# A decoder kernel whose narrow attentions multiply by values in zeroed columns, with row sums on VectorE and scaling on GpSimd

## The edit

The narrow attentions now normalise their probabilities before the transposes, as the wide one does: VectorE sums and inverts the rows, GpSimd scales them. Values stand in a buffer of one 40-column slot for each head, 8 columns of values and 32 of zeros. Each output is 32 products (4 heads of a group, 4 groups, 2 sequences) of 64x32 weights with 64 columns; the four heads of a group accumulate into the same 32 partitions, each adding zeros outside its own 8. The result is already turned, so the division and the fold are gone. In the first stage the scores of the two sequences go to two banks, and the products use the four quarters of the array in turn; all eight head pairs are one block, and the mask is applied by sequence. The layer norm there multiplies by gamma before it waits for the reciprocal deviation. The identity has a buffer of its own. The order of the steps is changed in both stages on every engine.

```diff
-    for g in range(PAIRS):
-        w = slice(g * 2 * BLOCK, (g + 1) * 2 * BLOCK)
-        mm = pe.matmul(b.bank[0][:, w], b.pT[:, g * P:(g + 1) * P], b.blocks[:, w], start=True, stop=True)
+    for h in range(4):
+        for r in range(4):
+            for seq in range(2):
+                keys, at = slice(seq * SEQ, (seq + 1) * SEQ), 4 * STRIDE * r + 32 * h
+                mm = pe.matmul(b.bank[seq][32 * r:32 * r + 32, 0:SEQ], b.values[keys, at:at + 32],
+                               b.pT[keys, (4 * r + h) * SEQ:(4 * r + h + 1) * SEQ], start=(h == 0), stop=(h == 3))
     mm.then_inc(sems.o_ps, 1)
...
-def own_outputs(dve, link, b, run, sems):
...
-def folded_outputs(pe, k, b, run, sems):
...
 def keep_outputs(act, b, run, sems):
-    act.wait_ge(sems.oT_ps, run.n)
-    act.activation(b.oT, b.bank[1][:, 0:P], ACT.Copy).then_inc(sems.oT_done, 1)
+    act.wait_ge(sems.o_ps, run.n)
+    for seq in range(2):
+        ins = act.activation(b.oT[:, seq * SEQ:(seq + 1) * SEQ], b.bank[seq][:, 0:SEQ], ACT.Copy)
+    ins.then_inc(sems.oT_done, 1)
...
+    def c_scaled(C_):
+        pool.wait_ge(s.E.rsum_done, C_.n)
+        scaled(pool, n, n.s, s.E)
+
+    def s_scaled(S_):
+        pool.wait_ge(s.D.rsum_done, S_.n)
+        scaled(pool, d, d.s, s.D)
...
-    def s_own(S_):
-        own_outputs(dve, link, d, S_, s.D)
+    def s_sums(S_):
+        row_sum(dve, link, d, d.s, S_, s.D).then_inc(s.D.rsum_done, 1)
...
-    def c_own(C_):
-        own_outputs(dve, link, n, C_, s.E)
+    def c_sums(C_):
+        row_sum(dve, link, n, n.s, C_, s.E).then_inc(s.E.rsum_done, 1)
...
-    def q_scores(Q_, half):
...
+    def q_scores(Q_):
+        pe.wait_ge(s.qkT_done, 4 * Q_.n)
+        for m in range(PAIRS):
             for seq in range(2):
                 for h in range(2):
                     rows, toks = slice(h * 64, h * 64 + 64), slice(m * P + seq * SEQ, m * P + seq * SEQ + SEQ)
-                    at = m % 4 * P + seq * SEQ
-                    mm = pe.matmul(q.bank[HALF_BANKS[half]][rows, at:at + SEQ], q.qkT[rows, toks],
+                    at = (h ^ seq) * 64
+                    mm = pe.matmul(q.bank[HALF_BANKS[seq]][at:at + 64, m * SEQ:(m + 1) * SEQ], q.qkT[rows, toks],
                                    q.qkT[rows, 1024 + toks.start:1024 + toks.stop], start=True, stop=True)
         mm.then_inc(s.s_ps, 1)
...
     def p_residual(P_):
-        link(normed(dve, p, P_, p.y, p.bank[1][:, 0:P], s.rstd_a))
-        link(dve.tensor_tensor(p.y, p.y, k.gamma[:, :], ALU.mult))
-        link(dve.tensor_tensor(p.y, p.y, P_.tile(k.x_all), ALU.add))
+        link(dve.scalar_tensor_tensor(p.y, p.bank[1][:, 0:P], p.mv[:, 0:1], k.gamma[:, :], ALU.subtract, ALU.mult))
+        dve.wait_ge(s.rstd_a, P_.n)
+        link(dve.scalar_tensor_tensor(p.y, p.y, p.rstd, P_.tile(k.x_all), ALU.mult, ALU.add))
         ln_stats(dve, link, p, p.y, s.var_b)
...
# order of the last stage on TensorE, after
+    if at[14]: m_shared_outputs(at[14])
+    if at[12]: c_turn(at[12])
+    if at[13]: e_hidden(at[13], 1)
+    if at[10]: s_turn(at[10])
+    if at[12]: c_outputs(at[12])
+    if at[10]: s_outputs(at[10])
+    if at[13]: e_weights_turned(at[13])
+    if at[12]: c_projected(at[12])
+    if at[10]: s_projected(at[10])
...
+    if at[9]: s_scores(at[9], 0)
+    if at[9]: s_scores(at[9], 1)
+    if at[14]: m_outputs(at[14], 1)
+    if at[14]: m_outputs(at[14], 2)
+    if at[10]: f_outputs(at[10])
+    if at[14]: m_outputs(at[14], 3)
+    if at[12]: e_shared(at[12])
+    if at[12]: e_hidden(at[12], 0)
```

More of the change, by code:

```diff
@@ L91, in shape_tables @@
     put("steps", 4.0 ** (RADIX_STEPS - 1) * np.arange(1, 4)[None])
-    fold = np.tile(np.eye(SEQ, dtype=np.float32), (2, 1))
-    return t, fold
+    return t, np.eye(P, dtype=np.float32)
 class Carver:
@@ L138, in cut, with decoder_kernel @@
     return ap.rearrange("p (a n) -> p a n", n=n)
-def decoder_kernel(nc, A, tables, fold_table, out):
+def decoder_kernel(nc, A, tables, identity, out):
     ctx = ExitStack()
@@ L148, in decoder_kernel @@
         k = Buffers()
-        (k.ident, k.causal, k.cos0, k.sin0, k.nsin0, k.cos1, k.sin1, k.nsin1, k.own_head,
-         k.head_mask, k.pair_mask, k.seq_mask, k.same_expert, k.earlier_chunk, k.slot0, k.iota, k.minus_half, k.cap, k.steps) = [table[:, a:b] for a, b in TABLE.values()]
-        k.A, k.tables, k.fold_table, k.table = A, tables, fold_table, table
+        (k.causal, k.cos0, k.sin0, k.nsin0, k.cos1, k.sin1, k.nsin1, k.own_head,
+         k.head_mask, k.pair_mask, k.same_expert, k.earlier_chunk, k.slot0, k.iota, k.minus_half, k.cap, k.steps) = [table[:, a:b] for a, b in TABLE.values()]
+        k.A, k.tables, k.identity, k.table = A, tables, identity, table
+        k.ident = sb("ident", P)[:, :]
         k.ctx_all = sb("ctx_all", TILES * D)
@@ L394 @@
 AHEAD = 3
-BLOCK = 2 * HD1 + 1
+STRIDE = 40
 class Run:
@@ L530, in c_rstd @@
         rstd(pool, k, b, C_, s.var_c, s.rstd_c)
[L532 to L538, removed]
+    if at[4]: c_rstd(at[4])
+    if at[0]: q_rotated(at[0], 0)
+    if at[0]: q_rotated(at[0], 1)
+    if at[0]: q_rotated(at[0], 2)
+    if at[2]: p_rstd_a(at[2])
+    if at[2]: p_rstd_b(at[2])
+    if at[0]: q_rotated(at[0], 3)
 def first_tensor(pe, k, s, gs, B, at):
@@ L571, in q_turned_back @@
         mm.then_inc(s.qkT_ps, 1)
-    def q_scores(Q_, half):
-        if not half:
-            pe.wait_ge(s.qkT_done, 4 * Q_.n)
-        for m in range(4 * half, 4 * half + 4):
+    def q_scores(Q_):
+        pe.wait_ge(s.qkT_done, 4 * Q_.n)
+        for m in range(PAIRS):
             for seq in range(2):
@@ L655, in g_logits @@
         pe.matmul(g.bank[:, 0:E0], g.x2T, k.gate_w[:, :], start=True, stop=True).then_inc(gs.lg_ps, 1)
[L657 to L683, removed]
+    if at[14]: c_outputs(at[14])
+    if at[11]: q_values(at[11], 1)
+    if at[11]: q_turned_back(at[11], 1)
+    if at[13]: c_context(at[13])
+    if at[11]: q_turned_back(at[11], 2)
+    if at[11]: q_turned_back(at[11], 3)
+    if at[13]: c_keys_values(at[13])
+    if at[11]: q_scores(at[11])
+    if at[10]: q_turned(at[10])
+    if at[14]: g_turned(at[14])
+    if at[13]: c_turned(at[13])
+    if at[10]: q_queries_keys(at[10], 0)
+    if at[13]: c_queries(at[13])
+    if at[10]: q_queries_keys(at[10], 1)
+    if at[13]: c_scores(at[13])
+    if at[12]: p_turn(at[12], 0)
+    if at[12]: p_turn(at[12], 1)
+    if at[10]: q_queries_keys(at[10], 2)
+    if at[12]: p_outputs(at[12])
+    if at[10]: q_queries_keys(at[10], 3)
+    if at[12]: p_first(at[12])
+    if at[13]: c_turn(at[13])
+    if at[12]: p_second(at[12])
+    if at[14]: g_logits(at[14])
+    if at[10]: q_values(at[10], 0)
+    if at[10]: q_turned_back(at[10], 0)
 def first_scalar(act, k, s, gs, B, at):
@@ L755, in g_exp @@
         act.activation(g.pr, gate_logits(k, G_), ACT.Exp, bias=g.gmx, accum_out=g.gsum).then_inc(gs.gate_exp, 1)
[L757 to L765, removed]
     if at[9]: g_turned(at[9])
-    if at[5]: q_turned(at[5])
-    if at[8]: c_queries(at[8])
+    if at[8]: c_exp(at[8])
+    if at[7]: p_relu(at[7])
+    if at[8]: c_turn(at[8])
     if at[9]: g_exp(at[9])
[L770 to L776, removed]
-    if at[5]: q_values(at[5], 0)
+    if at[5]: q_values(at[5], 0)
+    if at[5]: q_turned_back(at[5], 0)
+    if at[5]: q_values(at[5], 1)
+    if at[5]: q_turned_back(at[5], 1)
+    if at[7]: c_context(at[7])
+    if at[5]: q_turned_back(at[5], 2)
+    if at[5]: q_turned_back(at[5], 3)
+    if at[7]: c_keys_values(at[7])
+    if at[6]: p_exp(at[6])
+    if at[4]: q_turned(at[4])
+    if at[7]: c_turned(at[7])
+    if at[7]: c_queries(at[7])
+    if at[6]: p_keep(at[6], 0)
+    if at[6]: p_keep(at[6], 1)
+    if at[6]: p_outputs(at[6], 0)
+    if at[6]: p_outputs(at[6], 1)
 def first_vector(dve, link, k, s, gs, B, at):
@@ L790, in q_rotate, with q_masked @@
         dve.tensor_tensor(rb[:, :, hh:], src[:, :, 0:hh], over(k.sin0, 8), ALU.mult).then_inc(s.rope_parts, 1)
-    def q_masked(Q_, half):
-        if Q_.u > 1 and not half:
+    def q_masked(Q_, seq):
+        if Q_.u > 1 and not seq:
             dve.wait_ge(s.pT_ps, 2 * (Q_.u - 1))
-        dve.wait_ge(s.s_ps, 2 * Q_.u + half + 1)
-        masked_scores(dve, q.s[Q_.lane], half, q.bank[HALF_BANKS[half]][:, :], float(HD0) ** -0.5,
-                      k.causal).then_inc(s.masked, 1)
+        dve.wait_ge(s.s_ps, Q_.n)
+        dst = q.s[Q_.lane].rearrange("p (m q j) -> p m q j", q=2, j=SEQ)[:, :, seq, :]
+        dve.scalar_tensor_tensor(dst, cut(q.bank[HALF_BANKS[seq]][:, :], SEQ), float(HD0) ** -0.5,
+                                 over(k.causal[:, 0:SEQ], PAIRS), ALU.mult, ALU.add).then_inc(s.masked, 1)
     def p_shift(P_):
@@ L863, in g_choice @@
         link(dve.tensor_reduce(w, g.sc, X, ALU.add))
[L865 to L887, removed]
+    if at[6]: c_residual(at[6])
+    if at[5]: p_normed(at[5])
+    if at[4]: p_shift(at[4])
+    if at[7]: g_top(at[7])
+    if at[6]: c_normed(at[6])
+    if at[4]: p_sums(at[4])
+    if at[4]: p_scaled(at[4])
```

(184 more changed lines are left out.)

57 lines of the change are left out of this document (9 added, 48 removed).

## The program it belongs to

```python
# wide attention, 16 heads of 64
dots = jnp.einsum('bhid,bhjd->bhij', q, k) * scale
attn = jax.nn.softmax(jnp.where(causal, neg, dots), axis=-1)
out = jnp.einsum('bhij,bhjd->bhid', attn, v).transpose(0, 2, 1, 3).reshape(b, n, INNER)
out = jax.nn.relu(out @ W_o1) @ W_o2
out = (out - mean) * jax.lax.rsqrt(var + 1e-05) * gamma
...
# narrow attention, 16 heads of 8
s = jnp.where(causal, jnp.einsum('bhqd,bhkd->bhqk', q, k) / math.sqrt(dh), -jnp.inf)
a = jax.nn.softmax(s, axis=-1)
o = jnp.einsum('bhqk,bhkd->bqhd', a, v).reshape(b, n, d)
x = x + o @ Wo
...
# narrow cross attention, 16 heads of 8
scores = jnp.einsum('bihd,bjhd->bhij', Q, K) * SCALE + B_struct[:, None, :, :]
out = jnp.einsum('bhij,bjhd->bihd', jax.nn.softmax(scores, axis=-1), V).reshape(Bsz, Sq, D)
return out @ Wo.T + bo
```

## The kernel as it stood

| | before |
|---|---|
| time, median of 3 runs | 1164.66 us (1155.33 to 1176.64) |
| profiled execution: its own time, span | 1161.38 us, 1159.6 us |
| granted TensorE clock, mean | 0.864 of full |
| busy over the span: PE, DVE, ACT, POOL | 909.8, 748.4, 528.1, 310.3 us |
| busy in 60 to 440 us: PE, DVE, ACT, POOL | 290.0, 308.6, 151.6, 96.5 us of 380 |
| busy in 660 to 1160 us: PE, DVE, ACT, POOL | 446.3, 325.6, 306.8, 155.3 us of 500 |
| granted clock in these stretches | 0.91 and 0.84 |

### Profiler output for the unedited kernel

The page is one execution under the profiler, slowest core; times in us unless marked ns, Lnnn a source line. Parts: engine busy times, 40 slices in busy tenths (PEclk is TensorE's granted clock), DMA queues, the critical chain, the costliest instruction groups (busy, mean ns, idle before and its releaser), DMA issues. The chain is left out here.

```text
span 1159.6 us, 20050 instructions
## 1 busy us (share of the span) xinstructions
PE 909.8 (78%) x7409; PEld 738.2 (64%) x7409; DVE 748.4 (65%) x2192; ACT 528.1 (46%) x1391; POOL 310.3 (27%) x393
## 2 busy tenths in 40 slices
PE   0798887887886535675996269899999999999997
PEld 0465555555555434675664157788888888888886
DVE  0578888888886577765112334666778787777643
ACT  0244444444443312331332134566667677767753
POOL 1323233233231000370000313333334344222210
PEclk9999999999998555697999555678989899999978
DMA  9100000000000072046111100021222222111123
GB/s 302 55 2 1 2 1 2 1 2 1 2 1 1 1 234 75 4 108 148 43 35 36 17 5 6 6 43 42 47 61 59 53 50 46 40 42 41 40 56 72
DMA packets 35461, 51.62 MB, mean 45 GB/s; under 512 B 5104, under 2 KB 25974, under 8 KB 33060
## 3 DMA queue, kind: packets, MB, share of 16 engines
q1 hardware_dynamic: 29624, 43.39, 14.8%
q0 software_dynamic: 2048, 2.78, 1.4%
q10 hardware_dynamic: 3692, 4.17, 1.2%
HBM read 42.76 MB, written 8.98 MB: 45 GB/s over the span
## 5 line engine op out<-in xcount | busy, mean ns | idle before, releaser
L435 POOL TENSOR_TENSOR work<-work,table 128x1 f32<-128x1 f32 x144 | 83.9, 586 | 295.3 <-DVE work L430 295.3
L521 POOL TENSOR_TENSOR work<-work 128x512 f32<-128x512 f32 x64 | 80.9, 1270 | 214.6 <-DVE work L790 214.6
L1779 PE MATMUL bank<-work,early 128*128 128x128 f32 x512 | 74.4, 293 | 20.6 <-ACT work L1920 20.2
L1779 PEld LDWEIGHTS bank<-work,early 128*128 128x128 f32 x512 | 68.1, 207 | 24.6 <-ACT work L1920 23.9
L554 PE MATMUL bank<-early,work 128*128 128x512 f32 x128 | 72.1, 656 | 11.1 <-DVE work L446 10.0
L1929 ACT ACTIVATE work<-bank,vec 128x128 f32<-128x128 f32 x256 | 72.0, 414 | 3.2 <-PE bank L1779 3.2
L1487 PE MATMUL bank<-work 128*128 128x34 f32 x512 | 71.3, 305 | 1.6 <-ACT work L481 1.6
L1802 PE MATMUL bank<-early,work 128*128 128x128 f32 x512 | 71.0, 286 | 1.4 <-DVE work L2073 1.4
L1487 PEld LDWEIGHTS bank<-work 128*128 128x128 f32 x512 | 69.8, 222 | 3.3 <-issue 2.3
L475 PE MATMUL bank<-table,work 128*128 128x128 f32 x384 | 55.8, 293 | 18.2 <-ACT work L1863 14.2
L1802 PEld LDWEIGHTS bank<-early,work 128*128 128x128 f32 x512 | 64.9, 200 | 3.0 <-DVE work L2073 1.6
(11 more groups left out here) (315 smaller groups left out, 2278.4 us busy)
## 6 DMA issues: line engine op xcount, KB each, us to landing
work<-cw_rows SPq DMA_DIRECT2D x32, 256.0 KB
small<-cw_rows SPq DMA_DIRECT2D x32, 256.0 KB, 4.8
work<-in_L_ffn_ew SPq DMA_DIRECT2D x2, 2048.0 KB, 11.5
x_slots<-work SPq DMA_DIRECT2D x1, 2560.0 KB, 10.3
work<-in_itok_BxS SPq DMA_DIRECT2D x10, 256.0 KB
early<-in_itok_BxS SPq DMA_DIRECT2D x10, 256.0 KB, 5.8
y_slots<-work SPq DMA_DIRECT2D x16, 128.0 KB, 1.8
early<-in_L_attn_W_qkv ACTq DMA_DIRECT2D x1, 1536.0 KB
```

Source lines behind the costliest of these rows:

```text
L435: pool.tensor_tensor(b.rstd, b.ve, k.minus_half, ALU.pow).then_inc(rstd_ready, 1)
L521: pool.tensor_tensor(q.ra[:, w], q.ra[:, w], q.rb[:, w], ALU.add).then_inc(s.roped, 1)
L1779: mm = pe.matmul(x.bank[1 + q % 2][:, m * P:(m + 1) * P], k.w1_exp1[:, w], x.x5T, start=True, stop=True)
```

## Forecast, written ahead of the run

TensorE was taken to set the last stage's pace (busy 446 of 500 us), VectorE to be the fuller engine in the first. 1164.7 - 30 (last stage) - 10 (first stage) = about 1125 us, range 1090 to 1168.

## Timing with the edit

The kernel now needs 6.5% less time.

The changed kernel takes 1081.6 us (median of 4 runs, 1080.8 to 1083.6) where the kernel before took 1160.0 us in the runs beside it (1152.7 to 1176.6): a ratio of 0.935 with a 95% interval of 0.928 to 0.941.

What follows compares the result with a forecast made beforehand.

Steps and rivals of the forecast that it cites:

- the last stage's part: Last stage: 40 us saved over 16 tiles, less 10 us for waits that come back, 30 us net.
- the first stage's term, 10 us: First stage: one saved VectorE pass of 0.29 us and most of a 0.66 us wait, 16 x 0.6 = about 10 us.
- the wait ahead of the residual: First stage, VectorE: a wait of 0.66 us a tile, most of which was to be saved.
- perhaps more: First stage: the words added to its gain of about 10 us, with no size given.
- The scores on four quarters: First stage, TensorE: scores fall from 2.3 to about 1.2 us a tile, but VectorE is the fuller engine.
- the small products' saving: Last stage, TensorE: outputs and folds fall from 4.8 to 2.3 us a round, 40 us over 16 tiles.
- the row of products that walk over four quarters: Profile row used as price for the last stage's small products: 64 instructions of 64x64 weights in 1.16 us.
- the sum of 2.5 us a round: Last stage: the gain a round from small products at 2.3 us instead of 4.8 us.
- this chain: Last stage: sums and scaling add 1.22 us VectorE, 1.90 us GpSimd per attention before transposes; new order covers most.
- The other side that the prediction named, 1197 us: Last stage: products cost 4.6 us and the longer chain shows, 16 x 2 us slower; slower by over 2% had 0.11.
- every round of the last stage as 28.7 us: Last stage: rounds repeat every 28.7 us, with TensorE setting the pace.

## Review

### Why the prediction had the direction right and the size wrong

The direction was right and the gain twice as large as forecast: 78 us against 40 us. The changes to the two stages are worth about the same. With the last stage put back whole the kernel took 1121.2 us, so the last stage's part is worth 40 us, where 30 us were forecast, and about 39 us are left for the first stage's part, where 10 us were forecast. These 29 and 10 us, and 5 us by which the kernel before itself came out faster than the time that the forecast started from (1160.0 us in place of 1164.7 us), are the whole miss.

**The step that failed most is the first stage's term, 10 us: it gave the new order of the steps no price.** The term held one saved VectorE operation of 0.29 us and most of one wait, 0.6 us a tile. The operations gave about that: with the old order and the new operations a round fell from 21.84 to 21.20 us, 0.39 us of it VectorE's work and 0.25 us its idle time. The split was another than forecast, as the wait ahead of the residual only fell from 0.66 to 0.47 us; the new layer norm, the mask and the identity's own buffer were not separated. The order took the round on to 19.03 us. With the old order put back in this stage alone the kernel took 1100.9 us instead of 1081.6 us, so 19 us of the 39 are the order. The trace of before showed where it lay, in a line of VectorE's timeline and in its waits from 120 to 280 us (us in total, times, longest):

```profile
258.95 1.20 DVE L862 TENSOR_TENSOR work<-oh,lg_all 128x16 f32<-128x16 f32 x1
```

```profile
DVE work L440 <- POOL work L435: 9.8, 14, 0.7
DVE work L462 <- ACT work L705: 3.0, 8, 0.4
```

VectorE was busy for 19.0 of 21.84 us, 1.2 us of that in a product of 16 elements that stood under GpSimd's additions and takes 0.17 us elsewhere, and it waited twice for GpSimd (0.66 and 0.73 us) and once for ScalarE (0.38 us). The new order fills these waits; VectorE is busy for 18.09 of 19.03 us. The prediction named only the wait beside the changed operation; "perhaps more" was its only word on the rest.

**About 9 of the first stage's 39 us do not lie in the first stage.** With only the first stage changed, the last stage took 446.9 us from its first to its last block products and 456.5 us in the kernel before, with the same steps. Four early rounds of the same 713 TensorE instructions ran at a granted clock of 0.87 in place of 0.78 and were 9.0 us shorter. The kernel before took from 1144.5 to 1176.6 us over its runs, at a mean granted clock of 0.882 in its fastest and of 0.864 where it was profiled, so how much of this another run would show is open.

**The scores on four quarters were read rightly as cheap and idle.** They fall from about 2.1 to 1.16 us a tile, but put back on two quarters the kernel takes 1085.4 us, with steady rounds of 19.02 us as before that edit. VectorE sets this stage, as the prediction said.

**In the last stage the step that failed is to put the small products' saving down as time, at one to one.** Their price was close: the forecast took 2.3 us for both attentions' products from the row of products that walk over four quarters, and they take 1.75 us, in place of 3.7 us for block products and about 0.8 us for folds at full clock. But measured on its own the saving is worth little: in the old order of the last stage the small products bring 1121.2 us to 1114.6 us, 6.6 us. The new order with the block products brings a loss of 5 us, 1126.3 us. Together they bring 40 us, to 1081.6 us. With both missing, and with either one missing, steady rounds took 27.3 us on average; with both, 25.1 us. So the sum of 2.5 us a round came out near the 2.2 us measured, and its reason did not hold: that closeness is luck.

**Each part lifts a different limit.** With the block products in the new order TensorE is full: busy 26.6 of 27.3 us, with half clock in every round. With the small products in the old order TensorE waits 4.59 us a round until GpSimd has scaled the probabilities, a chain that sum, reciprocal and scaling had made longer. The prediction saw this chain and expected the new order to cover it; that held: TensorE waits 0.16 us there in the changed kernel. The other side that the prediction named, 1197 us, did not come about, since both its conditions failed: the products did not cost 4.6 us, and the chain was covered.

**The clock was left out.** The prediction took every round of the last stage as 28.7 us. In the kernel before, rounds of 28.7 us took turns with rounds of 25.8 us for a while, and later ones took 27.3 us each. The same with the old last stage behind the changed first one: two neighbouring rounds of the same 204 TensorE instructions took 25.77 us at a granted clock of 1.00 and 28.75 us at 0.88, so a fall to 1.2 GHz for a part of a round costs 3.0 us, and 1.5 us a round on average. Where the clock fell, the engine had just run the 3.7 us of block products. The changed kernel holds the full 2.4 GHz in all steady rounds. By this reckoning 1.5 of the 2.2 us that a steady round became shorter are the clock, and 0.65 us, from 25.77 to 25.12 us, are left of all the saved TensorE time. Four stretches of the kernel before and of the changed one, with the columns of the windows view, show it.

The kernel before:

```profile
820.00:880.00 60.00, 56.27 (x459) 51.32 (x459) 45.16 (x130) 43.24 (x110) 23.98 (x34) 0.94 0.20 45
880.00:940.00 60.00, 54.48 (x437) 49.51 (x437) 46.18 (x142) 41.88 (x108) 22.44 (x33) 0.94 0.20 44
```

The changed kernel:

```profile
820.00:880.00 60.00, 51.26 (x764) 44.27 (x762) 55.47 (x143) 45.98 (x125) 34.39 (x39) 1.00 0.21 45
880.00:940.00 60.00, 50.82 (x642) 43.19 (x643) 55.38 (x145) 42.84 (x121) 33.94 (x43) 1.00 0.30 64
```

The columns behind the length are TensorE, its weight loads, VectorE, ScalarE and GpSimd, then the granted clock. TensorE went from 54 to 56 us busy of 60 to 51, and VectorE from 45 to 46 us up to 55. From these busy times, and from the chain that ended last, of which VectorE now has 22% and TensorE 7%, VectorE is the limit of the new round; no run took work from VectorE to test it. TensorE is idle for about 3.6 us a round, so a still cheaper product alone has probably little left to win there.

The Trainium skill, in "TensorE: Matmul & The Clock Gate", section "What's actually happening", says that the chip gates TensorE's clock by how busy the engine has lately been. The trace agrees that the clock moves between two levels within a round. By the profile's busy time the order is the other way round here: the clock stood at 0.87 in a kernel with TensorE at 26.6 of 27.3 us, and at 1.00 with 21.5 of 25.1 us.

What stays open is the condition of that fall. It is not the block products alone: with the small products in the old order there are none, and the clock of a round was still 0.94, with the 16 transposes behind the wait of 4.59 us at half clock. With ten matmul instructions between the two attentions' block products the kernel took 1132.3 us: the clock rose to between 0.94 and 0.97, but the half clock stayed, and with a new wait of 1.09 us for ScalarE the round was 27.6 us. With the small products issued three times over, half clock came back as well, at 1183.0 us. Only the kernel with both the small products and the new order held the full clock, and no run took the clock's fall away alone.

The steady rounds are not the whole of the last stage's 40 us. From the first to the last outputs the old last stage and the new one differ by 36 us in the starts of their rounds: 25 us in eleven steady rounds, 8.6 us in the third and fourth round, and 3 us at the two ends. In the third and fourth round the clock was 0.75 and 0.87 with the old last stage and 0.91 and 0.92 in the changed kernel.

### What to carry to other kernels

When two engines are near their limits in turn, as in a software pipeline, a cheaper operation and a better order can each be worth little alone and much together: ask of every saved microsecond which limit the round meets next. Where a change brings new lists of steps, price them too: add up the waits of the fullest engine in one steady round, and look for short operations that take several times their usual time under another engine's work. Compare neighbouring rounds of the same instructions by granted clock before a saving on TensorE is priced: here the clock made 3.0 us of difference between two such rounds, more than the 2.2 us that the change took from a steady one.

### What the runs showed of the hardware

Products of 64x32 weights with 64 columns, walked over both row halves and the four column groups, issue every 13.7 ns (128 in 1.75 us); 64x64 products take 18 ns on four quarters (64 in 1.16 us) and 33 ns on two (64 in 2.08 us). The Trainium skill, in "TensorEngine Tiling (Array Packing)", section "Tiling Modes", lists the 64x32 configuration with eight tiles that work in parallel, which agrees with these rows.

In a longer row this rate did not last: of 384 of these instructions, the first 238 took 2.60 us, and then TensorE stood twice, for 1.61 and 2.00 us, without anything that the profile shows it to wait for. The 128 in a row of the changed kernel run without such a gap in its steady rounds.

Some short VectorE operations that start under a long GpSimd one end only with it: a product of two operands, 16 elements wide, took 1.20 us in place of 0.17 us in the kernel before, and a subtraction and scaling of 128 elements 1.02 us in place of 0.34 us in the changed one. In the changed kernel's last stage it shows again:

```profile
849.82 1.92 DVE L437 TENSOR_SCALAR x_all<-work 128x128 f32<-128x128 f32 x1 [0.25 <-POOL work L432]
851.67 0.34 DVE L437 TENSOR_SCALAR work<-work 128x128 f32<-128x128 f32 x1
```

The same operation takes 1.92 us under GpSimd's scaling, which runs from 849.77 to 851.66 us, and 0.34 us right behind it. Others are not held: a VectorE operation 16 elements wide that started under the same kind of GpSimd work (L861 at 258.69 us in the kernel before) took its usual 0.23 us. The Trainium skill, in "SBUF — State Buffer", section "SBUF: two separate sides", calls the port pair that the two engines share an exclusive lock, held for a whole instruction; these rows agree, and this is one of the things that fill VectorE now.
